# Mamba block on one core: evenly spread stages, one ring for u and y, SiLU in windows, and some decays kept in SBUF

### What does this kernel compute?

```python
xn = _layernorm(x)
xz = einsum('bld,ed->bel', xn, W_in);  x1, z = split(xz, 2, axis=1)
x1 = silu(causal_conv(x1, conv_w, taps=4) + conv_b)
dt_r, B, C = split(x1 @ W_x)                    # 32 + 16 + 16 rows
delta = softplus(W_dt @ dt_r + dt_bias);  A = -exp(A_log)
# for every channel d and state n, over the tokens t:
state = state * exp(delta_t * A[d, n]) + (delta_t * u_t) * B_t[n]
y_t   = sum_n state * C_t[n]
y = (y + D * u) * silu(z);  s = (y @ H) @ W_out.T
g = silu(sum_r xn @ factors[r] / sqrt(8) + bias)
out = x + s * g
```

### Which lines change?

- The decays of a step in `POOL_C` are written by ScalarE into `hp` in SBUF, not into PSUM, and the scan works there in place: both its inputs are then in SBUF. The three PSUM buffers serve the other steps alone. `POOL_C` has 5 steps of 16, not 6.
- SiLU is taken by ScalarE's own function; the tanh form with its VectorE product falls away for the x tiles, the z tiles and the mixing. ScalarE loads the SiLU table, and the exp/ln table again behind it, in two windows per group of 16 steps.
- `u`, `delta` and `g` become a ring `ug` of 26 tiles for u and y, and 4 buffers of delta; rings of 6 for `sz` and `gf`.
- All side stages have new written times, spread over the groups; the grid is 16 parts per step. The output of a batch is made tile by tile, one per group, during the next batch.
- The x projection goes into two halves of a bank, which VectorE adds. The folding of the Hadamard matrix into W_out, done once, goes from VectorE to GpSimd.

The core of the diff:

```diff
-POOL_C = (1, 4, 6, 9, 11, 13)
+POOL_C = (1, 4, 7, 10, 13)
+WINDOWS = (5.25, 14.25)
...
 def decay(k, i):
...
+                if pooled(k):
+                    m = pools(k)
+                    to = hp[:, m % 3, i, :]
+                    if i == 0 and m >= 3:
+                        e.wait_ge(n_accp, m - 2)
+                else:
+                    r = PAIR * dves(k) + i
+                    to = src[r % 3][:, :]
+                    if r >= 3:
+                        e.wait_ge(n_cd, r - 2)
-                e.activation(src[q % 3][:, :], delta[:, ring(b, tile), :], ACT.Exp, bias=0.0, scale=a)...
+                e.activation(to, delta[:, tile % 4, :], ACT.Exp, bias=0.0, scale=a)...
...
 def scan(k, i):
-                to = src[q % 3][:, :]
...
-                    to = hp[:, m % 3, i, :]
...
-                e.tensor_tensor_scan(to, src[q % 3][:, :], dbu[:, k % 3, i, :], 0.0, ALU.mult, ALU.add)...
+                h = hp[:, pools(k) % 3, i, :] if pooled(k) else src[(PAIR * dves(k) + i) % 3][:, :]
+                e.tensor_tensor_scan(h, h, dbu[:, k % 3, i, :], 0.0, ALU.mult, ALU.add)...
...
-                        e.activation(x_bank(b, i)[:, :], u[:, ring(b, i), :], ACT.Tanh)...
+                        e.activation(ug[:, s, :], ug[:, s, :], ACT.Silu)...
-                        e.activation(sp[i % 2][:, :], pb[:, :], ACT.Tanh, scale=0.5)...
+                        e.activation(sz[:, (b * DT + i) % SZ, :], z_bank(b, i)[:, :], ACT.Silu)...
-                        e.activation(gf[:, j, :], px[:, :], ACT.Tanh, scale=0.5)...
+                        e.activation(gf[:, (b * TT + j) % GF, :], px[:, :], ACT.Silu)...
...
-                    if now == slot(X_TILE[i] + 4.125):
-                        e.scalar_tensor_tensor(out=u[:, s, :], in0=x_bank(b, i)[:, :], scalar=1.0, in1=u[:, s, :], ...
-                    if now == slot(Z_TILE[i] + 2.125):
-                        e.scalar_tensor_tensor(out=sz[:, i % 4, :], in0=sp[i % 2][:, :], scalar=1.0, in1=pb[:, :], ...
-                    if now == slot(FFN[j] + 2.375):
-                        e.scalar_tensor_tensor(out=gf[:, j, :], in0=gf[:, j, :], scalar=1.0, in1=px[:, :], ...
...
+                for w in (*WINDOWS, FIRST_WINDOW):
+                    if ... now % (PARTS * NS) == slot(w) and (w > FIRST_WINDOW or step < NS):
+                        e.preload_act_table_set(SILU_SET)
+                        for k in range(1, 4):
+                            window(now, k)
+                        e.preload_act_table_set(LN_SET)
```

More of the change, by code:

```diff
@@ L27, with norm_at, x_at, taps_at @@
 EPS = 1e-5
-RING = 12
+UG = 26
+SZ = 6
+GF = 6
 LOADS = 7
-POOL_C = (1, 4, 6, 9, 11, 13)
[L36 to L47, removed]
+POOL_C = (1, 4, 7, 10, 13)
+PARTS = 16
+LN_SET, SILU_SET = "natural_log_exp_and_others", "silu_and_others"
+WINDOWS = (5.25, 14.25)
+FIRST_WINDOW = 2.25
+def norm_at(b, j):
+    return (-96 if b == 0 else -72 if b == 1 else -89.4) + .65 * j
+def x_at(b, i):
+    if b == 0:
+        return -88 + 8 * i
+    if b == 1:
+        return (1.25, 7.75, 10, 17.25, 23.75, 26, 33.25, 39.5)[i] - PERIOD
+    return (-6 + (i + 1) // 2) * NS + (1.25 if i % 2 else 9.25 if i == 0 else 8)
+def taps_at(b, i):
+    if b == 0:
+        return x_at(b, i) + 2.5
+    if b == 1 and i in (1, 4, 7):
+        return x_at(b, i) + 2.25
+    return (x_at(b, i) // NS) * NS + (5.625 if x_at(b, i) % NS < 4 else 14.5)
+def x_silu_at(b, i):
+    if b == 0:
+        return x_at(b, i) + 3.75
+    first = (taps_at(b, i) // NS) * NS
+    return first + WINDOWS[1] if taps_at(b, i) - first < 14 else first + NS + WINDOWS[0]
+def z_at(b, i):
+    if b == 0 and i < 4:
+        return (-5, -3, 2.75, 3)[i]
+    return (i // PAIR - 1) * NS + 2.875 if i % 2 else (i // PAIR - 2) * NS + 9.625
+def z_silu_at(b, i):
+    if b == 0 and i < 4:
+        return FIRST_WINDOW if i < 2 else WINDOWS[0]
+    return (i // PAIR - 1) * NS + WINDOWS[0] if i % 2 else (i // PAIR - 2) * NS + WINDOWS[1]
+def ffn_at(b, j):
+    if b == 0:
+        return (11.25, NS + 3.75, NS + 11.25, 2 * NS + 3.75)[j]
+    return (j - 2) * NS + 11.25
+def ffn_silu_at(b, j):
+    first = (ffn_at(b, j) // NS) * NS
+    return first + (WINDOWS[0] if ffn_at(b, j) - first < 5 else WINDOWS[1])
+XP = -17
+def dt_at(i):
+    return (i // PAIR - 1) * NS + (6.5, 7.25)[i % PAIR]
+def out_at(j):
+    return PERIOD + j * NS + 4.25
+def y_back_at(i):
+    return (i // PAIR + 1) * NS + (1.75, 2.6)[i % PAIR]
+BEGIN, END = -112, PERIOD
 def slot(time):
-    return int(time * EIGHTHS // 1)
+    return int(time * PARTS // 1)
 def pooled(k):
@@ L67, in dves, with ffns @@
     return k - pools(k)
+def ffns(q):
+    return (1, 3)[q] if q < 2 else q + 3
 class Count:
@@ L135, in program @@
         power = sb("power", [P, 1])
-        had = yts[:, 0, 0, :]
+        had = hp[:, 0, 0, 0:P]
+        x_in = [side[1][:, :], side[0][:, :], yts[:, 0, :, :].rearrange("p a b -> p (a b)"),
+                yts[:, 1, :, :].rearrange("p a b -> p (a b)")]
         src = [ps(f"src{i}", [P, TOK]) for i in range(3)]
@@ L211, in program, with ring, z_bank, out_bank @@
         p_fold = sem("p_fold")
[L213 to L218, removed]
+        f_part = [f_sb[:, :, :], gf[:, 0:4, :], sz[:, 0:4, :]] + [ug[:, i:i + 4, :] for i in (8, 12, 16, 20)]
+        f_part.append(chd[:, 0:2, :, :].rearrange("p a b c -> p (a b) c"))
+        fold_b = [b_rep[0], b_rep[1], c_rep[0], c_rep[1], c_rep[2], c_rep[3], sp[0], sp[1]]
+        def ring(b, i):
+            return (b * DT + i) % UG
         def final(b):
             return b == BATCH - 1
-        def ring(b, i):
-            return (b * DT + i) % RING
         def x_bank(b, i):
             return (pf, pb, px)[i % 3] if b == 0 else pf
[L230 to L234, removed]
+        def z_bank(b, i):
+            return px if b == 0 and i in (1, 3) else pb
+        def out_bank(b, j):
+            return pb if final(b) and j % 2 else px
         def due(now, norm, front, back):
             for b in range(BATCH):
-                at = now - b * PERIOD * EIGHTHS
-                if BEGIN * EIGHTHS <= at < (PERIOD + END) * EIGHTHS:
+                at = now - b * PERIOD * PARTS
+                if BEGIN * PARTS <= at < (PERIOD + END) * PARTS:
                     norm(b, at)
@@ L279, in front @@
                     for k in range(KT):
-                        if now == slot(X_TILE[i] + .375 * k):
+                        if now == slot(x_at(b, i) + .4 * k):
                             if k == 0:
@@ L315, in back @@
                     t, p = i // PAIR, i % PAIR
-                    if now == slot(t * NS + (.625, .75)[p]):
+                    if now == slot(t * NS + (1.25, 1.3)[p]):
                         e.wait_ge(n_du.sem, n_du.upto(b, i + 1))
@@ L339, in back @@
                                 mm.then_inc(n_z.sem, 1)
+                                begun["z"] += 1
                 for i in range(DT):
-                    if now == slot(Y_BACK[i // PAIR][i % PAIR]):
+                    if now == slot(y_back_at(i)):
+                        q = b * GROUPS + i // PAIR + 1
                         e.wait_ge(n_yts.sem, n_yts.upto(b, i + 1))
[L343 to L348, removed]
+                        if i % PAIR == 0:
+                            e.wait_ge(n_gf.sem, min(ffns(q - 1), BATCH * TT))
                         else:
                             e.wait_ge(n_g.sem, n_g.upto(b, i))
-                        if i == 4:
-                            e.wait_ge(n_gf.sem, n_gf.upto(b, TT))
                         for j in range(TT):
@@ L358, in back @@
                     for k in range(KT + 1):
-                        if now == slot(FFN[j] + .375 * k):
+                        if now == slot(ffn_at(b, j) + .4 * k):
                             if k == 0:
[L361 to L364, removed]
+                                q = b * GROUPS + int(ffn_at(b, j) // NS)
+                                if b == 0 and j == 0:
+                                    e.wait_ge(p_fscale, 1)
+                                    e.wait_ge(n_sz.sem, n_sz.upto(0, 4))
                                 else:
+                                    e.wait_ge(n_g.sem, 2 * q)
                                     e.wait_ge(n_gf.sem, n_gf.upto(b, j))
+                                    if q >= GROUPS:
+                                        e.wait_ge(n_o.sem, q - GROUPS + 1)
                             if k < KT:
@@ L390, in _ @@
             for now in TIMES:
[L391 to L396, removed]
+                step, part = divmod(now, PARTS)
+                if part in (8, 10) and 0 <= step - 1 < STEPS and not pooled(step - 1):
+                    accumulate(step - 1, part // 2 - 4)
+                if part in (1, 3) and 0 <= step - 3 < STEPS and pooled(step - 3):
+                    accumulate(step - 3, part // 2)
+                if now == slot(x_at(0, 0) - 1.5):
                     e.wait_ge(p_wout, 2 * 16)
@@ L433, in norm, with silu @@
```

(153 more changed lines are left out.)

266 lines of the change are left out of this document (120 added, 146 removed).

### What did one profiled run look like?

The page is one execution under the profiler, slowest core; times in us unless marked ns, Lnnn a source line. Parts: engine busy times, 40 slices in busy tenths (PEclk is TensorE's granted clock), DMA queues, the critical chain, the costliest instruction groups (busy, mean ns, idle before and its releaser), DMA issues. The chain is left out here.

```text
span 4324.4 us, 44925 instructions
## 1 busy us (share of the span) xinstructions
PE 3543.1 (82%) x13712; PEld 2040.1 (47%) x13712; DVE 3742.5 (87%) x4513; ACT 2175.7 (50%) x3454; POOL 3710.8 (86%) x1796
## 2 busy tenths in 40 slices
PE   6797878878888787878878788787887878878777
PEld 2444445444444445445445454444544444454444
DVE  6988979889898888979889798898988989888886
ACT  4555454554645446454454544546454464544542
POOL 2979889798888979889798897989989888897996
PEclk8887979889798897979979799797988979889797
DMA  4534445354454444535445353444535445354453
GB/s 159 174 131 169 163 135 182 130 167 158 142 180 132 171 151 149 183 118 180 147 151 180 127 182 131 167 163 135 189 125 170 153 144 185 125 176 146 145 172 106
DMA packets 362786, 669.49 MB, mean 155 GB/s; under 512 B 40721, under 2 KB 41105, under 8 KB 361266
## 3 DMA queue, kind: packets, MB, share of 16 engines
q1 hardware_dynamic: 362546, 666.63, 45.8%
HBM read 648.64 MB, written 17.83 MB: 154 GB/s over the span
## 5 line engine op out<-in xcount | busy, mean ns | idle before, releaser
L543 POOL TENSOR_TENSOR dbu<-u,b_rep 128x1024 f32<-128x1024 f32 x1024 | 2406.8, 2359 | 493.8 <-DVE hp L605 362.5
L420 ACT ACTIVATE src<-delta,a_sb 128x512 f32<-128x512 f32 x2048 | 1373.8, 685 | 1132.1 <-DVE chd L614 986.2
L605 DVE TENSOR_TENSOR_SCAN src<-src,dbu 128x512 f32<-128x512 f32 x1280 | 1517.0, 1213 | 130.6 <-POOL dbu L543 85.4
L260 PE MATMUL yt<-ident,chd 128*128 128x128 f32 x5120 | 891.2, 318 | 320.4 <-DVE chd L614 319.7
L260 PEld LDWEIGHTS yt<-ident,chd 128*128 128x128 f32 x5120 | 709.3, 164 | 857.4 <-DVE chd L614 580.3
L605 DVE TENSOR_TENSOR_SCAN hp<-src,dbu 128x512 f32<-128x512 f32 x768 | 908.9, 1207 | 127.0 <-ACT src L420 120.7
L550 POOL TENSOR_TENSOR hp<-hp,c_rep 128x1024 f32<-128x1024 f32 x384 | 904.9, 2357 | 0.0
L614 DVE TENSOR_TENSOR chd<-src,c_rep 128x512 f32<-128x512 f32 x1280 | 826.6, 674 | 0.0
L260 PE MATMUL yt<-ident,hp 128*128 128x128 f32 x3072 | 549.3, 331 | 265.9 <-POOL hp L550 265.7
L260 PEld LDWEIGHTS yt<-ident,hp 128*128 128x128 f32 x3072 | 458.9, 173 | 493.8 <-POOL hp L550 352.7
L336 PE MATMUL pb<-xnt,w_zt 128*128 128x512 f32 x1024 | 539.1, 628 | 76.0 <-DVE sz L657 75.4
(11 more groups left out here) (91 smaller groups left out, 2554.3 us busy)
## 6 DMA issues: line engine op xcount, KB each, us to landing
b_rep<-bc_dram SPq DMA_DIRECT2D x1024, 256.0 KB, 3.8
c_rep<-bc_dram SPq DMA_DIRECT2D x1024, 256.0 KB, 3.7
w_xt<-in_w_in SPq DMA_DIRECT2D x128, 256.0 KB, 4.4
w_zt<-in_w_in SPq DMA_DIRECT2D x128, 256.0 KB, 4.5
side<-in_x SPq DMA_DIRECT2D x96, 256.0 KB, 4.2
out<-side SPq DMA_DIRECT2D x64, 256.0 KB, 4.4
x_in<-in_x SPq DMA_DIRECT2D x32, 256.0 KB, 3.9
wc_sb<-in_w_out SPq DMA_DIRECT2D x2, 1024.0 KB, 8.6
```

Source lines behind the costliest of these rows:

```text
L260: mm = e.matmul(yt[i][:, j, :], data[:, m % 3, i, j * P:(j + 1) * P], ident[:, :], is_transpose=True, start=False, stop=k % NS == NS - 1 a ...
L420: e.activation(src[q % 3][:, :], delta[:, ring(b, tile), :], ACT.Exp, bias=0.0, scale=a).then_inc(n_decay, 1)
L543: e.tensor_tensor(dbu[:, k % 3, :, :], u[:, s:s + PAIR, :], b_rep[k % 3][:, None, :].broadcast_to([P, PAIR, TOK]), ALU.mult).then_inc(n_db ...
L605: e.tensor_tensor_scan(to, src[q % 3][:, :], dbu[:, k % 3, i, :], 0.0, ALU.mult, ALU.add).then_inc(n_scan, 1)
```

### How fast was the old version?

| | before |
|---|---|
| time, median of 3 runs | 4326.01 us (4325.64 to 4329.25) |
| time of the profiled execution | 4326.24 us, span 4324.4 us |
| VectorE (DVE) busy | 3742.5 us, 87% |
| GpSimd (POOL) busy | 3710.8 us, 86% |
| TensorE (PE) busy | 3543.1 us, 82% |
| ScalarE (ACT) busy | 2175.7 us, 50% |
| mean busy share of the 16 DMA engines, queue 1 | 45.8% |
| VectorE's waits for `dbu` of GpSimd / for decays of ScalarE / for the tanh of `gf` | 85.4 / 164.3 / 135.5 us |
| GpSimd's waits for scans | 475.3 us |

### Faster or slower?

Run time went up by 3.4%.

The changed kernel takes 4475.03 us (4473.72 to 4479.41, 4 runs) against 4326.33 us of the kernel before in the same series: a ratio of 1.0344, 95% interval 1.0326 to 1.0362. It is slower by 149 us. The profiled execution has a span of 4472.8 us.

What follows compares the result with a forecast made beforehand. VectorE and GpSimd together bound the kernel; taken in turns, GpSimd's 222 us and 36 us of scans need 258 us, with some 12 us of waits 270 us a batch. 16 x 270 + 120 = 4440 us, 8 times in 10 between 4170 and 4680.

Steps and rivals of the forecast that it cites:

- The collision: Pooled scans, now with both inputs in SBUF, alternate with GpSimd's SBUF-reading instructions instead of overlapping, as VectorE's adds did in the prologue.
- 1 to 2 us of VectorE's time per pooled step: Pooled steps: VectorE waits 1 to 2 us in each because its scans take turns with GpSimd.
- The case of both scans caught: A pooled step whose two scans both wait for GpSimd: up to 3 us of VectorE's waiting.
- VectorE's own 225 us a batch: VectorE's work in a batch, without its waiting for GpSimd in pooled steps: 225 us.
- 12 us of waits that remain: Waits still left in each batch after the even spread and the decays outside the PSUM buffers: some 12 us.
- GpSimd's bound of 258 us a batch: GpSimd in a batch: 222 us of its own work and 40 x 0.9 = 36 us of scans, taken in turns.
- The 120 us for prologue and tail: Time outside the 16 batches: about 100 us, and some 20 us of prologue growth with the folding on GpSimd.
- The way to the other side: Scans at half VectorE's rate spare GpSimd's reads or fall in its waits: batch 238 us, kernel about 3930; faster: chance 0.31.

### Why was the prediction right?

**The main cause.** The kernel was forecast at 4440 us and took 4475 us. It became 149 us slower because the scans of the pooled steps got both inputs in SBUF, decays and delta·u·B, and VectorE and GpSimd then take turns: a scan that is issued while a GpSimd instruction reads SBUF stands until that instruction ends, and the other way round. The 640 scans of these steps took 2147 ns each in the mean, where such a scan with its decays in PSUM takes 1207 ns. Those issued while a GpSimd instruction ran were longer by what was left of it, less about 0.12 us; the rest took at most 1214 ns. With the decays of these steps put back in PSUM and everything else kept, the kernel took 4090.1 us, so this one part costs 385 us, and the rest of the change gains 236 us. That part alone, put into the kernel before, made it 544 us slower (4870.3 us).

The Trainium skill, "SBUF — State Buffer", states in the section "Who interferes with whom" that VectorE with two SBUF inputs contends with a GpSimd instruction that reads SBUF, not with one that only writes it, and that with at most one SBUF input, outside its 2-port modes, it doesn't contend. Its section "SBUF: two separate sides" adds that whichever of the two starts first holds the shared port pair for its whole instruction. The traces agree in all these points. Two scans of together 2.33 us took 3.69 us, with GpSimd's product ending 1.48 us after they were issued. In a run where GpSimd filled `dbu`, the tiles of delta·u·B, with a constant and read nothing for it, the 91 pooled scans that started over such a fill took at most 1.22 us. With its decays in PSUM a pooled scan never took more than 1225 ns.

**The collision was read from the prologue of the kernel before, and carried over.** There GpSimd needed 14.43 us for five sums of 1.26 us beside adds of VectorE with two SBUF inputs. The prediction said that the scans would collide too. As its other side it kept that they might not, since a scan of 512 tokens takes 1207 ns where a product of the same size takes 674 ns, that is about half of VectorE's rate. They do collide, and take up to 3357 ns.

**1 to 2 us of VectorE's time per pooled step.** This was the price set on the collision. Against the run with the decays in PSUM, VectorE's busy time in the pooled scans grew by (1349.8 - 746.1) / 320 = 1.89 us per step of two scans, at the upper end. The case of both scans caught was priced at up to 3 us. A pair near the end shows 2.96 us (5.29 - 2.33), and the longest pair took 6.53 us in sum, about 4.1 us too much, so that limit was too low. It is not the rule, though: both scans are caught in 92 of 320 steps. 196 times GpSimd had its buffers full and stood idle for one of these scans (420.7 us in all).

**VectorE's own 225 us a batch, and 12 us of waits that remain.** With the decays in PSUM VectorE was busy for 225.6 us of a batch of 249.1 us. In the changed kernel it was busy for 262.6 us of one of 272.3 us, which leaves 9.8 us. So the terms are 225.6 us of its own, 37.7 us for 20 steps of 1.89 us, and 9.8 us of waits, 273 us in sum. Forecast were 225, 33 and 12 us, in sum 270: they held. Taken over 14 batches between x projections, which come once a batch, as the 264.0 us of the kernel before are, a batch came to (4117.7 - 310.9) / 14 = 271.9 us.

The rows of the x projection after the first, in the kernel after and in the one with the decays in PSUM; then one batch of each by engine (us, busy and count of PE, PEld, DVE, ACT, POOL, clock, DMA share, GB/s):

```profile
L778 DVE TENSOR_TENSOR xdbl<-pb,sp x15: 653/655/656, 310.9 to 4117.7; 64x512 f32<-64x512 f32 x15
L779 DVE TENSOR_TENSOR xdbl<-pb,sp x15: 655/658/659, 293.0 to 3771.5; 64x512 f32<-64x512 f32 x15
```

```profile
2214.00:2486.30 272.30, 215.04 (x857) 126.31 (x856) 262.55 (x271) 151.31 (x229) 237.74 (x108) 0.84 0.47 151
2284.90:2534.00 249.10, 206.96 (x857) 124.27 (x856) 225.58 (x270) 152.94 (x230) 222.37 (x108) 0.87 0.49 166
```

**GpSimd's bound of 258 us a batch was mis-sized.** The prediction added 222 us of GpSimd's own work and 36 us for 40 scans, all of them taken out of GpSimd's time. Its own work is 222.4 us a batch, as the run with the decays in PSUM shows. But the scans added only 15.4 us to it (237.7 us), and over the whole kernel 3842.0 - 3592.2 = 249.8 us: many scans run when GpSimd would wait for them anyway. It has 631 us of idle time in the changed kernel, VectorE 258 us. What lengthened the kernel is VectorE, which stands while GpSimd finishes. The forecast didn't suffer, because its sum used VectorE's side of the account.

**The 120 us for prologue and tail fit by luck.** They were 100 us, which is what 16 batches of 264 us leave of the kernel before, and 20 us for a longer prologue with the folding on GpSimd. In the changed kernel 16 batches of 271.9 us leave 125 us of 4475, against 102 us before, so the sum of 4440 us is short by 30 us in the batches and by 5 us here. But the prologue didn't grow. The first scan came 12.3 us earlier (93.0 against 105.3 us), and the end after the last scan stayed at 42.3 us. GpSimd stood idle early on in the kernel before, for 65 us at a stretch, and the folding fits in there. Ahead of its first product it had eight sums for delta to make, five of them in turns with VectorE's sums of the factors (14.43 us). Now it has two:

```profile
80.57 1.27 POOL L679 TENSOR_TENSOR delta<-delta,sp 128x512 f32<-128x512 f32 x1
83.25 2.67 POOL L679 TENSOR_TENSOR delta<-delta,sp 128x512 f32<-128x512 f32 x1 [0.91 <-ACT sp L588]
85.88 4.54 POOL L688 TENSOR_TENSOR ug<-ug,delta 128x512 f32<-128x512 f32 x2
90.49 10.22 POOL L657 TENSOR_TENSOR dbu<-ug,b_rep 128x1024 f32<-128x1024 f32 x4
```

What grew instead is the scans' own stretch at the ends: from the first scan to the last it was 47 us less than 16 batches before, and is 13 us less now. Why the first and the last batch are no longer as much shorter than the others stays open.

**The way to the other side.** Without a collision a batch was to take 238 us and the kernel 3930 us. With the decays in PSUM, which takes the collision away, a batch took (3771.5 - 293.0) / 14 = 248.5 us and the kernel 4090 us. That is not quite the same case, since the shared PSUM buffers bring waits back; what the changed kernel would take with free PSUM buffers and no collision wasn't measured. The gain of the other parts taken together is real: against the kernel before, VectorE has 112.6 us less to do and 124.0 us less idle time, together the 236.6 us of span. How it divides among SiLU, the spread and the other parts no run shows.

### What carries over to other kernels?

Before an operand of a VectorE instruction is moved from PSUM to SBUF, count the instruction's inputs that are then in SBUF: with two of them, each meeting with a GpSimd instruction that reads SBUF can cost nearly that instruction's whole length (here up to 2.16 of 2.36 us, and 0.94 us a scan in the mean). It shows as a longer duration with a wide spread from min to max, not as idle time. A busy share that rises (87% to 94%) while the instruction count falls is the sign to look at min/median/max of one line. A change made of several parts is best timed with its riskiest part taken out: here that turned 3.4% slower into 5.5% faster.

### What did the runs show of the hardware that was not expected?

- A scan collides although it takes 1207 ns where a product takes 674 ns: 412 of the 640 pooled scans took over 1.3 us. Here only GpSimd's reads matter: over a fill, which reads nothing, none of 91 was longer than 1.22 us.
- The collision costs the two engines very differently, though they take turns: 585 us on VectorE's busy time, 250 us on GpSimd's. That fits GpSimd's instructions being twice as long (2.36 against 1.2 us), and its standing idle for one of these scans 196 times in 320 steps.
- The windows of the changed kernel hold 258 table loads of 1283 ns, 331 us of ScalarE, where the kernel before had 33 loads in all. No run left them out, so their price is not shown. But VectorE waited for decays for 47 us in the changed kernel, and for 164 us in the kernel before. ScalarE stood idle for 1548.5 us ahead of decays until VectorE's products by C freed the PSUM buffers, so there was room for the loads.
